# Mixture of experts: rows and answers scattered in place of two gathers, and a contiguous final pass

## The edit

Before the recurrent stage, `blank_rows` writes zeros over both row arrays in DRAM from ScalarE's queue. `route` no longer sorts: each normalised row gets two more columns, the token's number and its weight, and GpSimd scatters it to its seat (or, when it is not kept, past the seats). `experts` loads 512 seats with one plain transfer; TensorE transposes the rows into two halves of 64 partitions, and both layers run on tiles of 64 rows, the second with the hidden rows streaming through and the weights held; two transposes turn the answers back. VectorE weights them and clears what is not finite in this stage, and GpSimd scatters 512 answers to their tokens (blank seats go past the tokens). `add_answers`, in place of `combine`, adds 14 contiguous pieces of answers to tokens that were loaded during `experts`.

```diff
+ROW = C + 2
+BLANKS = 16
+BLANKED = 8 * REGION // (P * BLANKS)
+CHUNK = 28 * C
+CHUNKS_OUT = TOKENS // P * C // CHUNK
...
+def blank_rows(ctx, nc, seats, answers):
...
+        @block.scalar
+        def _(act):
+            act.wait_ge(cleared, 1)
+            for n in range(BLANKED):
+                act.dma_start(seats_of[n], zero[:, 0:BLANKS * ROW]).then_inc(blanked, 16)
+            for n in range(CHUNKS_OUT):
+                act.dma_start(answers_of[n], zero[:, :]).then_inc(blanked, 16)
...
+        def dve_xn(dve, turn):
+            u, r, g = turn.odd, turn.r, turn.g
+            dve.wait_ge(rstd_ready, g + 1)
+            after(dve, scattered[r], turn.quad * 16 * RT)
+            settle(dve)
+            tt(rows[:, r, :, 0:C], xc[:, u, :, :], on_tiles(rstd[:, u, :], C), ALU.mult).then_inc(xn_ready, 1)
...
-        def pool_move(pool, turn):
...
+        def pool_scatter(pool, turn):
+            r, g = turn.r, turn.g
+            pool.wait_ge(number_ready, g + 1)
+            settle(pool)
+            need(pool, sit.sem, g * sit.per + sit.per)
             for t in range(RT):
-                nc.gpsimd.tensor_scalar(moved[:, u, t, :], column[:, :], order[:, u, t:t + 1], None, ALU.is_equal).then_inc(moved_ready, 1)
+                nc.gpsimd.indirect_dma_start(seats, bass.IndirectOffsetOnAxis(ap=index[:, r, t:t + 1], axis=0), rows[:, r, t, :], None,
+                                             bounds_check=SLOTS + TOKENS - 1, oob_is_err=False).then_inc(scattered[r], 16)
...
+        def sync_load(sp, turn):
+            r, g = turn.r, turn.g
+            need(sp, meta_ready, g - 3)
+            sp.dma_start(rows[:, r, :, :].rearrange("p k c -> p (k c)"), seats_of[bass.ds(g, 1)].rearrange("n p k -> p (n k)")).then_inc(rows_in[r], 16)
...
+                rows_of = slice(t % 2 * C, t % 2 * C + C)
+                i = nc.tensor.matmul(ps_t[rows_of, t // 2 * P:t // 2 * P + P], rows[:, r, t, 0:C], ident[:, :], start=True, stop=True)
...
+            for f in range(2):
+                for side in range(2):
+                    part = slice(side * C, side * C + C)
+                    i = nc.tensor.matmul(ps_h[2 * u + side][:, f * 2 * P:f * 2 * P + 2 * P], w1[part, e, f * P:f * P + P], xt[part, u, :], start=True, stop=True)
+            i.then_inc(h_psum, 1)
...
+            for f in range(2):
+                for side in range(2):
+                    i = nc.tensor.matmul(ps_y[side * C:side * C + C, 0:2 * P], w2[:, e, f, :], hid[:, u, f, side, :], start=(f == 0), stop=(f == 1))
             i.then_inc(y_psum, 1)
+
+        def pe_back(pe, turn):
...
+            for a in range(2):
+                i = nc.tensor.transpose(ps_r[u][:, a * P:a * P + P], yt[:, u, a * P:a * P + P], ident[:, :])
...
+            for f in range(2):
+                for side in range(2):
+                    i = nc.scalar.activation(hid[:, u, f, side, :], ps_h[2 * u + side][:, f * 2 * P:f * 2 * P + 2 * P], ACT.Relu, bias=b1[:, e, f:f + 1])
...
+            ts(yt[:, u, :], ps_y[:, 0:2 * P], b2[:, e:e + 1], None, ALU.add).then_inc(yt_ready, 1)
+
+        def dve_end(dve, e, turn):
...
+            dve.wait_ge(back_psum, g + 1)
+            dve.wait_ge(meta_ready, g + 1)
+            c.did(ts(seat[:, r, :], seat[:, r, :], float(4 * P * PER), None, ALU.add))
+            c.did(tt(y[:, :, :], ps_r[u][:, 0:PER * C].rearrange("p (t c) -> p t c", t=PER), meta[:, r, :, 1:].broadcast_to([P, PER, C]), ALU.mult))
...
+            c.did(nc.vector.tensor_copy(index[:, r, :], target[:, :]))
             c.end()
...
+        def pool_scatter(pool, turn):
+            r, g = turn.r, turn.g
+            need(pool, end.sem, g * end.per + end.per)
+            for t in range(PER):
+                nc.gpsimd.indirect_dma_start(answers, bass.IndirectOffsetOnAxis(ap=index[:, r, t:t + 1], axis=0), res[:, r, t, :], None,
+                                             bounds_check=TOKENS + SLOTS - 1, oob_is_err=False).then_inc(scattered[r], 16)
...
+def add_answers(nc, x_all, x_loaded, answers, out):
...
+                for n in range(CHUNKS_OUT):
+                    after(sp, sum_ready, n - 5)
+                    sp.dma_start(y[:, n % 6, :], answers_of[n]).then_inc(y_in[n % 6], 16)
...
+                    dve.wait_ge(y_in[n % 6], n // 6 * 16 + 16)
+                    nc.vector.tensor_tensor(x_of, x_of, y[:, n % 6, :], ALU.add).then_inc(sum_ready, 1)
...
+                    act.wait_ge(sum_ready, n + 1)
+                    act.dma_start(out_of[n], x_all[:, n * CHUNK:(n + 1) * CHUNK]).then_inc(stored, 16)
...
+        blanked = blank_rows(ctx, nc, seats, answers)
+        fast_weights(nc, V, x)
         weights = expert_weights(ctx, nc, V)
...
+        route(nc, V, x, seats, filled, blanked)
...
+        experts(nc, x, x_all, x_loaded, seats, filled, answers, weights)
+        add_answers(nc, x_all, x_loaded, answers, out)
```

More of the change, by code:

```diff
@@ L1553, in need, with _ @@
         settle(eng)
+def blank_rows(ctx, nc, seats, answers):
+    zero = ctx.enter_context(nc.sbuf_tensor("zero", [P, CHUNK], F32))
+    cleared, blanked = ctx.enter_context(nc.semaphore("cleared")), ctx.enter_context(nc.semaphore("blanked"))
+    seats_of = seats[0:SLOTS, :].rearrange("(p n k) c -> n p (k c)", p=P, k=BLANKS)
+    answers_of = answers[0:TOKENS, :].rearrange("(p n k) c -> n p (k c)", p=P, k=CHUNK // C)
+    with nc.Block() as block:
+        @block.vector
+        def _(dve):
+            nc.vector.memset(zero[:, :], 0.0).then_inc(cleared, 1)
+        @block.scalar
[5 more added lines that the diff above has]
+                act.dma_start(answers_of[n], zero[:, :]).then_inc(blanked, 16)
+    return blanked
 def expert_weights(ctx, nc, V):
@@ L1567, in load, with route @@
                 sp.dma_start(o, i).then_inc(loaded, 16)
[L1568 to L1575, removed]
+            with nc.allow_non_contiguous_dma(reason="biases by column"):
+                for e in range(2):
+                    rows = slice(e * C, e * C + C)
+                    load(w1[rows, :, :], V["moe_w1"].rearrange("e d f -> d e f"))
+                    load(b2[rows, :], V["moe_b2"].rearrange("e c -> c e"))
+                load(w2[:, :, :, :], V["moe_w2"].rearrange("e (h p) d -> p e h d", p=P))
+                for h in range(2):
+                    load(b1[:, :, h], V["moe_b1"][:, h * P:h * P + P].rearrange("e p -> p e"))
+    return w1, w2, b1, b2, loaded
+def route(nc, V, x, seats, filled, blanked):
     with ExitStack() as ctx:
@@ L1582, in sem @@
             return ctx.enter_context(nc.semaphore("r_" + name))
-        banks = [ctx.enter_context(nc.psum_tensor(f"r_bank{i}", [P, 512], F32)) for i in range(8)]
-        ps_t, ps_logits, ps_count, ps_sorted, ps_idle = banks[0:2], banks[2:4], banks[4], banks[5:7], banks[7]
-        base, jump, slots, weight = table
+        banks = [ctx.enter_context(nc.psum_tensor(f"r_bank{i}", [P, 512], F32)) for i in range(6)]
+        ps_t, ps_logits, ps_count, ps_idle = banks[0:2], banks[2:4], banks[4], banks[5]
         def by_tile(bank, part=0):
@@ L1603, in route @@
         sq = sb("sq", [P, RT, C])
-        xn = sb("xn", [P, 4, RT, C])
-        s, m, ss, var, rstd = [sb(n, [P, RT]) for n in ("s", "m", "ss", "var", "rstd")]
+        rows = sb("rows", [P, 4, RT, ROW])
+        s, m, ss, var = [sb(n, [P, RT]) for n in ("s", "m", "ss", "var")]
+        rstd = sb("rstd", [P, 2, RT])
         xt = sb("xt", [C + 1, 2, RT * P])
         top, first, total, share, slot, kept = [sb(n, [P, RT]) for n in ("top", "first", "total", "share", "slot", "kept")]
-        order = sb("order", [P, 2, RT])
@@ L1609, in route @@
-        z, ez, eq, ranked, choice, less, place, seat, taken, rise, own = [sb(n, [P, RT, E]) for n in (
-            "z", "ez", "eq", "ranked", "choice", "less", "place", "seat", "taken", "rise", "own")]
+        gap = sb("gap", [P, RT])
+        index = sb("index", [P, 4, RT], I32)
+        z, ez, eq, ranked, choice, place, seat, own = [sb(n, [P, RT, E]) for n in (
+            "z", "ez", "eq", "ranked", "choice", "place", "seat", "own")]
         sums = [sb(f"sums{i}", [P, 4 + RT, E]) for i in range(4)]
@@ L1622, in route @@
[L1622 to L1626, removed]
+        pick = Steps(sem("pick"), 8)
+        sit = Steps(sem("sit"), 16)
+        squared, rstd_ready, xn_ready, xt_psum, xt_ready, logit_psum, ez_ready, count_psum, number_ready = [sem(n) for n in (
+            "squared", "rstd_ready", "xn_ready", "xt_psum", "xt_ready", "logit_psum", "ez_ready", "count_psum", "number_ready")]
@@ L1705, in pe_count @@
         def pe_count(pe, turn):
-            need(pe, pick.sem, turn.g * pick.per + 7)
-            rows = [t[:, :, :].rearrange("p t e -> p (t e)") for t in (choice, choice, less)]
-            for part, (what, row) in enumerate(zip((upto, ones, ones), rows)):
+            need(pe, pick.sem, turn.g * pick.per + 6)
+            row = choice[:, :, :].rearrange("p t e -> p (t e)")
+            for part, what in enumerate((upto, ones)):
```

(189 more changed lines are left out.)

238 lines of the change are left out of this document (37 added, 201 removed).

## What the kernel has to compute

```python
def ffn(h, gate_w, gate_b, w1, b1, w2, b2):
    x = h.reshape(T, D)
    logits = x @ gate_w + gate_b
    probs = jax.nn.softmax(logits, axis=-1)
    idx = jnp.argmax(probs, axis=-1)
    prb = jnp.take_along_axis(probs, idx[:, None], axis=1)[:, 0]
    one_hot = jax.nn.one_hot(idx, E, dtype=jnp.float32)
    pos = (jnp.cumsum(one_hot, axis=0) * one_hot).sum(-1).astype(jnp.int32) - 1
    kept = pos < C
    pos_safe = jnp.where(kept, pos, C)
    buf = jnp.zeros((E, C, D), dtype=h.dtype).at[idx, pos_safe].set(x, mode='drop')
    hmid = jax.nn.relu(jnp.einsum('ecd,edf->ecf', buf, w1) + b1[:, None, :])
    ybuf = jnp.einsum('ecf,efd->ecd', hmid, w2) + b2[:, None, :]
    pos_g = jnp.minimum(pos, C - 1)
    y_tok = ybuf[idx, pos_g] * (prb * kept)[:, None]
    y = y_tok.reshape(B, L, D)
    return jnp.nan_to_num(y, nan=0.0, posinf=10000.0, neginf=-10000.0)
...
h = h + ffn(_layernorm(h, axis=-1), gate_w, gate_b, w1, b1, w2, b2)
```

## Baseline

| what | value |
|---|---|
| median of 3 runs | 10,978.01 us (10,937.3 to 10,985.17) |
| the profiled execution, its span | 10,965.54 us, 10,963.8 us |
| busy share of PE, PEld, DVE, ACT, POOL | 81%, 55%, 55%, 33%, 40% |
| DMA queue q0 (indirect transfers) | 28,928 packets, 29.68 MB, 9.1% of 16 engines' span |
| DMA queue q1 (all other data) | 398,716 packets, 139.05 MB, 5.1% of 16 engines' span |

### One profiled run, no edit

The page is one execution under the profiler, slowest core; times in us unless marked ns, Lnnn a source line. Parts: engine busy times, 40 slices in busy tenths (PEclk is TensorE's granted clock), DMA queues, the critical chain, the costliest instruction groups (busy, mean ns, idle before and its releaser), DMA issues. The chain is left out here.

```text
span 10963.8 us, 241090 instructions
## 1 busy us (share of the span) xinstructions
PE 8929.7 (81%) x81570; PEld 6020.6 (55%) x81570; DVE 6057.1 (55%) x17569; ACT 3575.2 (33%) x6611; POOL 4409.4 (40%) x7166
## 2 busy tenths in 40 slices
PE   7999999996888888885899799799799588898400
PEld 5666666664555555553566566566566366454200
DVE  7888888875666666664333333333333277455322
ACT  4555555553555555553111111111111022222100
POOL 4655566554555555542100110100110067555655
PEclk9999999997999999997999899999999878678755
DMA  0000000000000000000000000000000011547699
GB/s 7 12 13 13 12 11 12 13 14 12 15 15 15 15 15 15 15 16 14 2 2 2 3 2 2 3 2 2 2 2 2 6 48 45 32 37 38 51 49 59
DMA packets 428784, 176.45 MB, mean 16 GB/s; under 512 B 367831, under 2 KB 407451, under 8 KB 428315
## 3 DMA queue, kind: packets, MB, share of 16 engines
q0 software_dynamic: 28928, 29.68, 9.1%
q1 hardware_dynamic: 398716, 139.05, 5.1%
q10 hardware_dynamic: 672, 0.80, 0.0%
HBM read 100.33 MB, written 94.77 MB: 18 GB/s over the span
## 5 line engine op out<-in xcount | busy, mean ns | idle before, releaser
L644 POOL TENSOR_SCALAR k_rows<-kt,head_mask 64x196 f32<-64x196 f32 x3840 | 1691.5, 457 | 1288.0 <-ACT kt L522 1235.8
L569 DVE TENSOR_REDUCE row_max<-bank 128x8 f32<-128x392 f32 x1024 | 577.0, 563 | 971.7 <-PE bank L448 960.1
L532 ACT COPY probs_t<-bank 128x512 f32<-128x512 f32 x1024 | 599.5, 585 | 1405.4 <-PE bank L459 1381.3
L448 PE MATMUL bank<-k_rows,q_rows 128*64 128x392 f32 x3840 | 1004.9, 548 | 4.8 <-POOL k_rows L644 4.5
L472 PE MATMUL bank<-v_blk,probs_t 128*64 128x18 f32 x16384 | 924.2, 214 | 1.7 <-DVE oa L595 1.7
L472 PEld LDWEIGHTS bank<-v_blk,probs_t 128*64 128x64 f32 x16384 | 821.7, 137 | 168.8 <-issue 160.3
L1518 POOL TENSOR_SCALAR f_d_ends<-f_dps,f_cnow 128x64 f32<-128x64 f32 x56 | 23.9, 442 | 1951.6 <-DVE f_dps L1432 1951.6
L368 POOL TENSOR_TENSOR ln_rstd<-ln_var,neghalf 128x4 f32<-128x4 f32 x512 | 519.3, 1014 | 575.3 <-DVE ln_var L345 575.3
L2069 POOL DMA_INDIRECT e_rows<-sorted_rows,e_index x512 | 542.7, 1060 | 389.8 <-DVE e_index L2061 246.7
L459 PE MATMUL bank<-ident,probs 128*128 128x128 f32 x4096 | 635.7, 278 | 63.2 <-ACT probs L526 62.9
L572 DVE TENSOR_TENSOR probs<-bank,row_max 128x392 f32<-128x392 f32 x1024 | 582.2, 569 | 106.5 <-DVE row_max L569 0.5
(11 more groups left out here) (395 smaller groups left out, 18409.2 us busy)
## 6 DMA issues: line engine op xcount, KB each, us to landing
answers<-e_res SPq DMA_DIRECT2D x128, 128.0 KB, 3.2
first<-xo SPq DMA_DIRECT2D x256, 49.0 KB
xa<-shifted_in SPq DMA_DIRECT2D x256, 49.0 KB
second<-xo SPq DMA_DIRECT2D x256, 49.0 KB
r_xg<-x_tokens SPq DMA_DIRECT2D x49, 256.0 KB, 2.8
sorted_rows<-r_packed SPq DMA_DIRECT2D x49, 256.0 KB, 2.1
c_xg<-x_tokens SPq DMA_DIRECT2D x49, 256.0 KB, 15.3
out<-c_res SPq DMA_DIRECT2D x49, 256.0 KB, 25.0
```

The lines of the kernel that those rows point to most:

```text
L448: i = nc.tensor.matmul(ps_s[p % 2][HALF * half:HALF * half + HALF, 0:KEYS], q_rows[:, u, w, :], rows_of(group)[:, u, w, :, :].rearrange("p ...
L532: nc.scalar.copy(probs_t[:, p % 2, :, :].rearrange("p a b -> p (a b)"), ps_pt[p % 2][:, :]).then_inc(pt_ready, 1)
L569: nc.vector.tensor_reduce(row_max[:, p % 2, :], s, AX.X, ALU.max).then_inc(max_ready, 1)
L644: i = nc.gpsimd.tensor_scalar(rows_of(group)[0:C, u, windows, h, :], src_k, head_mask[:, h:h + 1], 1.0, ALU.mult, ALU.mult)
```

## A guess before measuring

The prediction took GpSimd's indirect transfers to set the pace of routing and experts once the combination's store waits went. Its terms, -530 + 92 - 245 + 110 = -573 us, gave 10,405 us, range 10,230 to 10,680.

## Measured

The kernel now needs 6.5% less time.

The kernel after takes 10,254.5 us (median of 4 runs, 10,251.14 to 10,255.98) against 10,969.85 us for the kernel before (four runs, one more than in the table ahead), a ratio of 0.9351 (0.9332 to 0.937). The profiled spans, 10,963.8 and 10,249.4 us, differ by 714.4 us. The stages do not overlap, so the first start of each can be read off.

What follows compares the result with a forecast made beforehand.

Steps and rivals of the forecast that it cites:

- The final stage waits for its own stores, and long lines cure it: Final combination: it waits for its own 256 KB stores; 28 transfers of 0.92 MB with long lines gain 530 us.
- The contiguous pass at 150 us: Final pass: 28 transfers, about 206 us one after the other, take 150 us with loads and stores side by side.
- GpSimd sets the pace of routing, +92 us: Routing: eight indirect transfers plus the power take GpSimd 12.6 us per group, 49 groups, 618 us, 92 us lost.
- The experts at 702 us: Experts: four indirect transfers per group on GpSimd, 5.5 us, 128 groups, 702 us; 245 us gained, TensorE and VectorE staying under.
- Blanking, +110 us: Ahead of the recurrent stage: 30 MB of zeros from ScalarE's queue take 246 us, partly exposed, 110 us lost.
- The way to end slower, dear scatters: Routing and experts: 904 scatters at 2.2 us each, stages about 2,070 us, kernel about 11,155 us; chance of slower 0.08.

## Review

### Why the prediction was right, and where its reasons were not

The forecast was 10,405 us and the measurement 10,254.5 us, inside the range and 150 us below its centre. The main cause of the gain of 714 us is the final stage, 683 us before and 64 after, in three parts. First, about 150 us were a hot DRAM row, one that many gathers read over and over: one expert, full early, left nearly all later tokens gathering the same seat. With those tokens' indices spread over rows of their own, the gathers' share of the DMA engines' time fell from 68.1% to 8.9%, and the final stage of the kernel before fell to 534 us. Second, those 534 us were the issue of 392 gathers on GpSimd (406 us busy, 119 us issue); with the gather replaced by plain loads the stage took 207.5 us, short lines and all. Third, VectorE was busy for 187 of these 207.5 us with weighting the answers, clearing what is not finite and adding. The change does the first two, and loads the tokens, during the experts, and leaves 14 additions of 2.0 us; with lines of 256 bytes in place of 7 KB this pass took 91 us, with the long lines 64. The gathers are gone too: scatters in routing took their place, where GpSimd gave up the building of permutations, and the addresses of these are all different.

- **"The final stage waits for its own stores, and long lines cure it" (530 us).** Size near (619 us measured), reason wrong. VectorE's 363 us of waiting ended on the store, but the store was waiting for DMA engines that the gathers held: 68.1% of the engines' time against 16.2% for all loads and stores. With 2 KB lines alone the stage took 697 us, and undoing the 7 KB lines in the kernel after cost the pass only 27 us, and the experts, which load the tokens, 32. The failed step was to take the transfer that ended a wait for its cause; the share of each queue in that stretch would have told. Nor would a cured store have brought the stage down to the pass: at the forecast's own price of 1.37 us, 392 gathers fill 537 us of GpSimd.
- **The contiguous pass at 150 us.** It took 64 us, and this is the largest mis-sized term. The price came from a 256 KB transfer of 2.1 us, about 125 GB/s. Most of these 2.1 us does not go by size, since transfers of 1 KB in the kernel before took 1.7 us from issue to landing; 28 transfers of 0.92 MB kept both queues full at a mean of 389 GB/s, loads and stores together. The Trainium skill, "DMA: Bandwidth & Descriptors", section "Specifications", puts the fabric's ceiling at 435 GB/s. The traces agree: the pass moved 417 to 443 GB/s in most slices of 1.65 us, the blanking 413 to 428 in most of its slices.
- **GpSimd sets the pace of routing, +92 us.** Measured +91.8 us, with GpSimd occupied for 617 of 636 us, against 618 forecast. The stage's start and end, some 34 us that the forecast left out, are the same before and after.
- **The experts at 702 us.** Measured 698 us, with GpSimd the limit, as said, but partly by luck: a scatter and its issue cost 1.23 us there and not 1.37 (630 us for 512), and 68 us of start and waits, which the forecast left out, made up for it. The gain of 250 us was laid to less work on TensorE and VectorE alone. With the blank seats' rows spread, at the price of a few more index operations, the experts of the kernel before took 847 us against 978 to 1,006 us on the same chip: about half of the gain was the same hot-row effect. Most of that effect was not waiting: the same matmuls kept TensorE busy for 761 us at a mean granted clock of 0.87, against 857 to 892 us at 0.73 to 0.77. The rest of the gain came from TensorE's work, 761 us there and 483 us in the kernel after.
- **Blanking, +110 us.** Measured +59 us. The reason held: the recurrent stage's first work moved by 59.4 us because ScalarE was still issuing zeros until 5,214.6 us, when the block could end. 30 MB went out in 75 us, not the 246 priced at the same wrong rate (which for 30 MB gives 241).
- **The way to end slower, dear scatters.** It did not come: all 904 scatters took 0.9% of the engines' time over the kernel, where the gathers had taken 9.1%. The gathers' share was the hot row's price: spread gathers took 8.9 to 9.6% of their stages, scatters about 7%. Rows in random order were not put to the test, though: the router dropped 41,704 of 50,176 tokens, and these, like the blank seats, go to rows in the order of their numbers.

In all, about 300 us of the 714 are hot rows (131 to 159 us in the experts, against runs on the same chip that left that stage alone, and 149 to 163 us in the final stage). Against the profiled execution of the kernel before, whose experts took 948 us at a mean granted clock of 0.82, it is about 250. The kernel before with both gathers spread took 0.9808 (0.9784 to 0.9832) of its time, even though its longer index chain cost routing some 85 us.

### What to carry to other kernels

When a wait ends on a transfer, look at which queue holds the DMA engines in that stretch before blaming that transfer. In routed or masked work, see where the padding points: an index cut off at one value turns masked lanes into repeated reads of one row, which cost these two stages 250 to 300 us here, where the router sent 49,544 of 50,176 tokens to one expert. Once that is gone, count the indirect transfers per stage at GpSimd's price (here 1.23 to 1.37 us per 128 rows, issue included) and put them where GpSimd has time.

### What the hardware showed that was not expected

Gathers of 256-byte rows took 57.6% and 68.1% of 16 engines while most lanes read one row, and 9.6% and 8.9% when the rows differed, with the same instructions, sizes and counts. In the experts this reached TensorE mostly as a lower granted clock (0.73 to 0.77, against 0.87 with the rows spread) and a longer busy time for the same matmuls. The Trainium skill, "DMA: Bandwidth & Descriptors", section "Latency and other measured facts", gives HBM access 0.2 us on average and 2 us at high load; no run here measures one access, but the runs show a cost that depends on addresses, at little traffic (41 GB/s in the slow stretch). Where in the memory the repeated reads queue up is not shown here. Whether writes to one row would be as dear was not tried, nor whether rows in random order cost more than rows in sequence. The Trainium skill, "DMA: Bandwidth & Descriptors", section "Specifications", asks for transfers of at least 512 bytes for line rate. The runs agree: with lines of 256 bytes the final pass took 91 us in place of 64.
